# New slot tables for a graph-convolution layer on one NeuronCore, with 16 in place of 12 units emptied by VectorE

## The chip, the core and the metric

The kernel runs on one core of a Trainium2 chip. The metric is device time in microseconds (us) of one execution, the median of several runs. The engines are TensorE (PE in the profile, its weight loads PEld), VectorE (DVE), ScalarE (ACT), GpSimd (POOL) and SyncE (SP), which issues every DMA here.

## The reference, cut to what matters

```
x: (48 samples, 256 channels, 128 times, 17 joints)
inp_i  = conv1x1(x)                                   i = 0..2                 ("s1")
Af_i   = c3w . tanh(c1w.mean_t(x) - c2w.mean_t(x)) * alpha + A_i               ("projections", "topologies")
y      = relu(gbn_s * sum_i einsum(Af_i, inp_i) + gbn_b + x)                   ("s2", the graph product)
h_k    = relu(conv1x1(y)); out_k = temporal conv of h_k, 5 taps, dilation 1, 2 ("s3", "conv")
m      = maxpool_t(relu(conv1x1(y))); p = conv1x1(y)                           ("s3")
out    = relu(concat(out_0, out_1, m, p) + x)
```

All data are float32. The 1x1 convolutions and the temporal ones are made of three products of a high and a low part each (line 769, `three`); graph products, projections and topologies are plain float32 products.

## The kernel before, in words

The program is a software pipeline over the samples, written out by hand. Step n runs over 36 slots, q = 0 to 35. In slot q every engine does unit q of s1 for sample n+1 (six joint groups k of six blocks b, q = 6k + b; groups have three joints, the first has two), and beside it what the tables at the top (lines 65 to 97) put into slot q for sample n, and into slot q + 36 for sample n-1. So a table entry of 36 or more lies in the next step: `S3H_AT = (34, 37, ...)` puts chunk 0 of s3 into slot 34 and chunk 1 into slot 1 of the following step.

Each engine runs its own list in order. Within a slot TensorE does s1 of the unit, then `topologies` (`TOP_AT`), `s2` (`S2_AT`), `projections` (`PROJ_AT`), then s3 and conv. A unit of s1 is six matmuls into one of two PSUM banks (q % 2). Unit q + 2 needs that bank empty again: VectorE empties it if q is in `DVE_UNITS` (line 105), else ScalarE (`take_s1`, lines 454 and 647). It goes to one of two staging tiles by k % 2, from there by DMA to a scratch in device memory (`write_inp`, L314), and comes back turned, in eighths e, into a ring of three (`read_inp`, L332). `s2` of eighth e (64 matmuls) writes two banks ps_tr (e even) or ps_c (e odd), which ScalarE and VectorE copy to yT (`take_s2`, `S2_OUT`, lines 472 and 664). The five topologies use the ps_tr banks too and are copied by `take_top` (lines 460, 653).

VectorE turns yT in chunks k of 16 times (`turn_y`, line 678), adds x (`add_x`, line 685), and after ScalarE's relu and rounding (`y_high`, line 490) makes the low part (`y_low`, line 690). Only then TensorE may do s3 of that chunk. VectorE also rounds h (`h_high`, line 697), adds the plain branch (`plain`, line 701), the pooling (three long instructions, lines 712 to 723) and the convolutions (line 732). GpSimd makes the low part of x (`x_low`, line 398), that of h (line 416) and the running sum of x over time (`x_sum`, line 411), from which VectorE makes the mean (line 628). The projections (line 796) need the mean and the bank ps_tr1, emptied by VectorE of the eighth 6. VectorE then forms the differences (633, 635) and ScalarE the tanh (line 481, `TANH_AT`).

SyncE issues loads of x (L305), stores (L338, waits for both halves of the output), the writes and the reads; a load into a buffer waits for the store out of it.

Nothing is planned at run time: the tables set the order, semaphores alone hold an engine back.

## Time and profile before

| | us |
|---|---|
| runs | 3679.1, 3679.21, 3685.78 (median 3679.21) |
| the profiled execution | 3670.18 |
| its span, first to last instruction | 3668.4 |
| TensorE busy | 3537.8 (96%) |
| VectorE busy | 2742.0 (75%) |
| ScalarE busy | 2533.8 (69%) |
| GpSimd busy | 1345.0 (37%) |
| data DMA, share of 16 engines' span | 82% |

A busy TensorE is drawn somewhat long in such a profile, as matmuls are pipelined and their ends are modelled: of a matmul of 0.34 us the next starts after 0.17. Idle time of an engine that is not the bottleneck costs nothing. "Idle before" in square brackets names what ended the wait; "issue" is time in which the engine waited for nothing that the profile shows.

### The profile page before, as it was taken

Reading aid. Unit: us, or ns where it says so; the run is one execution under the profiler, and the core shown is the slowest. Engines: PE = TensorE matmul, PEld = TensorE weight load, DVE = VectorE, ACT = ScalarE, POOL = GpSimd, SP = SyncE. Lnnn points to the kernel's source line nnn. Section 1 sums busy time; section 2 is a strip of 40 time slices with the busy share of each in tenths; the row PEclk is TensorE's granted clock in tenths of the full one; section 3 lists DMA queues with packets and bytes.
Section 4 is the critical chain, followed back from the end, with each engine's and each line's share of the span. In section 5 each row is a group of like instructions: output and inputs, shape, how many; then the busy total and the mean of one; then the engine's idle time right before and its main releaser. Section 6 shows DMA issues by size and latency. Waiting matters only on the chain.

```text
span 3668.4 us, 108780 instructions
## 1 busy us (share of the span) xinstructions
PE 3537.8 (96%) x45792; PEld 3272.1 (89%) x45792; DVE 2742.0 (75%) x4591; ACT 2533.8 (69%) x4705; POOL 1345.0 (37%) x1012
## 2 busy tenths in 40 slices
PE   5999999999999999999999999999999999999996
PEld 5898998999999998999989999999899998999985
DVE  4677876777777777777778777777677777877787
ACT  3667776777767776777677767777677767776764
POOL 2343334333343334333433334333433343334331
PEclk9999999999999999999999999999999999999997
DMA  7888888888888888788888888788878888888873
GB/s 245 257 277 255 258 272 276 250 256 263 283 257 253 268 280 268 250 262 275 278 251 260 266 272 267 245 267 284 258 248 264 272 280 251 260 269 280 262 232 107
DMA packets 928530, 951.67 MB, mean 259 GB/s; under 512 B 20294, under 2 KB 657195, under 8 KB 928048
## 3 DMA queue, kind: packets, MB, share of 16 engines
q1 hardware_dynamic: 928048, 944.72, 82.0%
q8 instruction: 367, 6.01, 0.6%
q14 instruction: 115, 0.94, 0.1%
HBM read 511.71 MB, written 432.93 MB: 258 GB/s over the span
## 4 chain that ended last, share of the span: by engine, by line
PE 85%; DVE 10%; issue 2%; DMA 1%; SPq 1%; ACT 1%; POOL 0%; DVEq 0%; POOLq 0%; ACTq 0%
PE ps_inp L773 15%; PE ps_inp L775 13%; PE ps_inp L774 13%; PE ps_tr L831 5%; PE ps_tr L809 5%; PE ps_c L831 4%; PE ps_c L773 4%; PE ps_c L774 4%; PE ps_c L775 4%; PE ps_h L773 3%; PE ps_m L773 3%; PE ps_h L775 2%; PE ps_m L775 2%; PE ps_h L774 2%; PE ps_m L774 2%; DVE inp L647 2%
## 5 line engine op out<-in xcount | busy, mean ns | idle before, releaser
L773 PE MATMUL ps_inp<-x_high,rw_high 128*128 128x384 f32 (+1 forms) x3456 | 1176.3, 340 | 42.4 <-POOL x_low L398 33.3
L454 ACT ACTIVATE inp<-ps_inp,derived 128x384 f32<-128x384 f32 (+1 forms) x1152 | 643.6, 564 | 751.3 <-PE ps_inp L775 745.0
L775 PE MATMUL ps_inp<-x_high,rw_low 128*128 128x384 f32 (+1 forms) x3456 | 1135.3, 328 | 0.0
L774 PE MATMUL ps_inp<-x_low,rw_high 128*128 128x384 f32 (+1 forms) x3456 | 1134.1, 328 | 0.3 <-issue 0.3
L398 POOL TENSOR_TENSOR x_low<-x,x_high 128x768 fp32r<-128x768 f32 (+1 forms) x288 | 645.5, 2241 | 791.2 <-ACT x_high L445 791.2
L416 POOL TENSOR_TENSOR h_low<-h,h_high 128x272 fp32r<-128x272 f32 x384 | 258.2, 672 | 1508.1 <-DVE h_high L697 1508.1
L773 PEld LDWEIGHTS ps_inp<-x_high,rw_high 128*128 128x128 f32 x3456 | 651.7, 189 | 120.9 <-issue 74.4
L774 PEld LDWEIGHTS ps_inp<-x_low,rw_high 128*128 128x128 f32 x3456 | 653.5, 189 | 4.4 <-issue 4.4
L775 PEld LDWEIGHTS ps_inp<-x_high,rw_low 128*128 128x128 f32 x3456 | 651.6, 189 | 0.1
L502 ACT ACTIVATE h<-ps_h,derived 64x136 f32<-64x136 f32 x1536 | 565.0, 368 | 117.0 <-PE ps_h L775 102.3
L647 DVE TENSOR_SCALAR inp<-ps_inp,derived 128x384 f32<-128x384 f32 (+1 forms) x576 | 336.3, 584 | 347.1 <-PE ps_inp L775 334.4
L732 DVE TENSOR_TENSOR x<-ps_c,x 64x374 f32<-64x374 f32 (+1 forms) x576 | 307.3, 534 | 290.7 <-PE ps_c L775 282.4
L678 DVE STREAM_TRANSPOSE z<-yT 128x512 f32<-128x512 f32 x768 | 497.5, 684 | 2.0 <-DVE yT L664 0.2
L445 ACT ACTIVATE x_high<-x 128x768 fp32r<-128x768 f32 (+1 forms) x288 | 435.3, 1512 | 36.8 <-DMA x<-in_x 21.4
L411 POOL TENSOR_TENSOR x_sum<-x_sum,x 128x544 f32<-128x544 f32 x288 | 392.0, 1361 | 11.6
L685 DVE TENSOR_TENSOR z<-z,x 128x544 f32<-128x544 f32 x384 | 307.9, 822 | 4.9
L773 PE MATMUL ps_c<-h_high,w_high 128*128 128x374 f32 (+1 forms) x864 | 291.5, 337 | 10.3 <-POOL h_low L416 10.3
L774 PE MATMUL ps_c<-h_low,w_high 128*128 128x374 f32 (+1 forms) x864 | 286.8, 332 | 1.2 <-issue 1.2
L775 PE MATMUL ps_c<-h_high,w_low 128*128 128x374 f32 (+1 forms) x864 | 286.3, 331 | 0.1
L690 DVE SCALAR_TENSOR_TENSOR y_low<-z,y_high 128x544 fp32r<-128x544 f32 x384 | 268.0, 718 | 0.8 <-ACT y_high L490 0.7
L773 PE MATMUL ps_h<-y_high,w_high 128*128 128x272 f32 x768 | 237.1, 309 | 31.3 <-DVE y_low L690 26.9
L490 ACT ACTIVATE y_high<-z 128x544 fp32r<-128x544 f32 x384 | 248.1, 665 | 14.3 <-DVE z L685 13.1
(66 smaller groups left out, 5806.9 us busy)
## 6 DMA issues: line engine op xcount, KB each, us to landing
inpT<-inp_by_row SPq DMA_DIRECT2D x384, 1024.0 KB, 9.1
inp_by_row<-inp SPq DMA_DIRECT2D x480, 576.0 KB, 5.6
x<-in_x SPq DMA_DIRECT2D x96, 748.0 KB, 8.2
out<-x SPq DMA_DIRECT2D x96, 748.0 KB, 5.5
inp_by_row<-inp SPq DMA_DIRECT2D x96, 384.0 KB, 3.9
x<-in_x SPq DMA_DIRECT2D x48, 680.0 KB, 4.7
out<-x SPq DMA_DIRECT2D x48, 680.0 KB, 3.8
inp_by_row<-yT SPq DMA_DIRECT2D x6, 832.0 KB, 8.3
```

Source lines behind the costliest of these rows:

```text
L398: nc.gpsimd.tensor_tensor(chunk(xl[k % 2], k), by_joint(r, k), chunk(xh[k % 2], k).bitcast(F32), ALU.subtract).then_inc(xl_ready, 1)
L411: nc.gpsimd.tensor_tensor(acc[:, :, :], first, xb[r][:, :, (i + 1) * ACC:(i + 2) * ACC], ALU.add).then_inc(acc_step, 1)
L445: nc.scalar.activation(chunk(xh[k % 2], k), by_joint(r, k), ACT.Copy).then_inc(xh_ready, 1)
L454: nc.scalar.activation(staged(k, b), ps_s[q % 2][:, 0:vs * T].rearrange("c (v t) -> c v t", t=T), ACT.Identity, bias=der[:, D_IN + b:D_IN ...
L502: ins = nc.scalar.activation(in_rows(hf[k % 2][e * CH:(e + 1) * CH, br, :], br), steps_of(ps_h[rows, 0:YW], br, e), ACT.Relu, bias=der[row ...
L647: nc.vector.tensor_scalar(staged(k, b), ps_s[q % 2][:, 0:vs * T].rearrange("c (v t) -> c v t", t=T), der[:, D_IN + b:D_IN + b + 1], None, ...
L678: ins = nc.vector.transpose(z[k % 2][:, cb, :, :], yT[:, cb, k * TS:(k + 1) * TS, :])
L685: nc.vector.tensor_tensor(rows, rows, buf[:, :, chunk_cols(k)].rearrange("c b (t u) -> c b t u", u=V), ALU.add).then_inc(z_ready, 1)
L773: nc.tensor.matmul(out, w[0], a[0], start=first, stop=False)
L774: nc.tensor.matmul(out, w[0], a[1], start=False, stop=False)
L775: return nc.tensor.matmul(out, w[1], a[0], start=False, stop=last)
L831: ins = nc.tensor.matmul(banks[cb][QW * g:QW * g + V, i * T:(i + 1) * T], top[HB * cb:HB * cb + KC, :, QW * g + 4 * e + i], inpT[HB * cb:H ...
```

## The change

The tables that place the topologies, graph products, projections, tanh, mean, the y chain, s3, the convolutions, the copies, the stores, loads, splits, sums and reads get new entries. The number of units emptied by VectorE goes from 12 to 16. No instruction is added or removed in all; four takes of s1 per sample go from ScalarE to VectorE.

```
-TOP_AT = (0, 2, 2, 5, 9)
-TOP_OUT = (1, 2, 2, 5, 9)
-S2_AT = (11, 12, 15, 15, 21, 21, 24, 27)
-S2_OUT = (12, 12, 16, 16, 21, 22, 27, 27)
-PROJ_AT = 27
-TANH_AT = 28
-MEAN_AT = 26
+TOP_AT = (0, 2, 2, 4, 4)
+TOP_OUT = (1, 2, 3, 4, 7)
+S2_AT = (10, 11, 13, 15, 21, 21, 25, 26)
+S2_OUT = (11, 12, 15, 16, 21, 22, 26, 26)
+PROJ_AT = 26
+TANH_AT = 30
+MEAN_AT = 25
-YTR_AT = (28, 30, 33, 36, 37, 41, 42, 47)
-ADD_AT = (28, 32, 33, 37, 37, 42, 43, 47)
-YH_AT = (30, 35, 35, 38, 40, 45, 45, 49)
-YL_AT = (32, 36, 36, 38, 41, 45, 45, 49)
+YTR_AT = (28, 30, 33, 36, 37, 39, 42, 46)
+ADD_AT = (29, 32, 33, 37, 37, 43, 43, 47)
+YH_AT = (30, 35, 35, 38, 39, 45, 45, 48)
+YL_AT = (30, 36, 36, 38, 41, 45, 45, 49)
-S3M_AT = (34, 37, 38, 42, 44, 47, 49, 51)
-M_AT = (36, 36, 39, 43, 46, 47, 50, 52)
-HH_AT = (34, 38, 39, 43, 45, 48, 51, 57)
-PL_AT = (35, 36, 38, 41, 44, 47, 49, 53)
-HL_AT = (34, 38, 42, 43, 48, 48, 51, 54)
+S3M_AT = (34, 37, 38, 41, 44, 47, 49, 52)
+M_AT = (35, 36, 40, 43, 44, 47, 50, 51)
+HH_AT = (33, 38, 38, 43, 47, 48, 53, 55)
+PL_AT = (33, 36, 39, 41, 43, 48, 50, 52)
+HL_AT = (35, 37, 40, 45, 49, 49, 52, 55)
-CA0_AT = (44, 51, 59)
-CA1_AT = (41, 53, 58)
-OUTA_AT = (45, 54, 61)
-POOL_AT = (40, 50, 54)
-OUTB_AT = (43, 51, 60)
-STORE_AT = (46, 54, 61)
-LOAD_AT = (12, 21, 25)
-XH_AT = (32, 0, 6, 14, 19, 25)
-XL_AT = (34, 1, 12, 14, 24, 31)
-XSUM_AT = (14, 17, 23, 24, 24, 25, 27)
-READ_AT = (4, 4, 4, 12, 13, 17, 17, 21)
+CA0_AT = (43, 49, 58)
+CA1_AT = (43, 56, 59)
+OUTA_AT = (46, 57, 60)
+POOL_AT = (41, 48, 52)
+OUTB_AT = (46, 54, 56)
+STORE_AT = (48, 55, 59)
+LOAD_AT = (16, 23, 23)
+XH_AT = (33, 0, 6, 14, 19, 24)
+XL_AT = (35, 0, 12, 15, 25, 31)
+XSUM_AT = (16, 19, 24, 24, 25, 25, 25)
+READ_AT = (3, 3, 3, 10, 13, 14, 16, 19)
-DVE_UNITS = (0, 1, 4, 8, 13, 18, 22, 25, 26, 29, 32, 35)
+DVE_UNITS = (0, 1, 2, 4, 5, 13, 14, 15, 18, 19, 21, 22, 24, 29, 30, 33)
```

`S3H_AT`, `H_AT`, `CV0_AT` and `CV1_AT` stay: (34, 37, 38, 40, 43, 47, 49, 50), (34, 37, 38, 41, 44, 47, 49, 51), (45, 49, 58) and (42, 52, 59).

## Rows read from the trace of the kernel before

**Rows 1.** Windows: steps 1-46, end, a step's start (PE, PEld, DVE, ACT, POOL).

```profile
139.40:3559.20 3419.80, 3369.71 (x43887) 3121.54 (x43885) 2602.58 (x4372) 2422.10 (x4508) 1287.13 (x965) 1.00 0.84 264
3559.20:3668.40 109.20, 71.05 (x870) 62.18 (x868) 83.96 (x141) 55.02 (x115) 11.77 (x16) 0.83 0.37 124
...
1773.20:1783.20 10.00, 9.55 (x99) 8.71 (x98) 9.84 (x19) 8.14 (x17) 3.47 (x2) 1.00 0.31 87
```

**Rows 2.** Who waited for whom in steps 1 to 46 (us, times, longest).

```profile
PEld ps_inp L773 <- DVE inp L647: 21.9, 75, 0.6
...
PEld ps_h L773 <- DVE y_low L690: 20.1, 31, 0.8
...
PE ps_tr L796 <- DVE yT L664: 14.2, 45, 0.3
...
PE ps_c L831 <- issue: 12.5, 12, 2.0
...
PEld ps_inp L773 <- ACT inp L454: 4.8, 29, 0.2
```

**Rows 3.** Timeline of VectorE, slots 26 and 27 (start us, us).

```profile
1834.85 0.62 DVE L647 TENSOR_SCALAR inp<-ps_inp,derived 128x384 f32<-128x384 f32 x1 [0.36 <-PE ps_inp L775]
1835.38 1.14 DVE L628 TENSOR_REDUCE xm<-x_sum 128x34 f32<-128x544 f32 x1
1836.45 0.67 DVE L664 COPY yT<-ps_tr 113x512 f32<-113x512 f32 x1
```

**Rows 4.** Timeline of TensorE, slot 27.

```profile
1835.79 1.16 PE L831 MATMUL ps_c<-inpT,top 52*17 52x128 f32 x64
1837.27 0.82 PE L796 MATMUL ps_tr<-xm,c12T 128*96 128x17 f32 x8 [0.32 <-DVE yT L664]
```

**Rows 5.** Timeline of VectorE and of TensorE at a turn of steps, slots 0 and 1.

```profile
1775.90 1.35 DVE L690 SCALAR_TENSOR_TENSOR y_low<-z,y_high 128x544 fp32r<-128x544 f32 x2
...
1776.67 0.39 PE L773 MATMUL ps_h<-y_high,w_high 128*128 128x272 f32 x1 [0.45 <-DVE y_low L690]
```

**Rows 6.** Timeline of TensorE: first matmuls of units 30, 31, 33 and 34.

```profile
1840.11 0.34 PE L773 MATMUL ps_inp<-x_high,rw_high 128*128 128x384 f32 x1
...
1841.35 0.44 PE L773 MATMUL ps_inp<-x_high,rw_high 128*128 128x384 f32 x1
...
1843.65 0.34 PE L773 MATMUL ps_inp<-x_high,rw_high 128*128 128x384 f32 x1
...
1844.69 0.34 PE L773 MATMUL ps_inp<-x_high,rw_high 128*128 128x384 f32 x1
```

**Rows 7.** Timeline of ScalarE, slots 28 to 30.

```profile
1839.74 2.10 ACT L481 ACTIVATE tanh_blocks<-x_sum,derived 32x289 f32<-32x289 f32 x3
1841.86 0.58 ACT L454 ACTIVATE inp<-ps_inp,derived 128x384 f32<-128x384 f32 x1
```

**Rows 8.** Timeline of TensorE: first and last of ten halts after slot 15's pair.

```profile
328.29 0.27 PE L831 MATMUL ps_c<-inpT,top 52*17 52x128 f32 x1 [1.08 <-issue]
...
3303.59 0.45 PE L774 MATMUL ps_inp<-x_low,rw_high 128*128 128x384 f32 x1 [0.35 <-issue]
```

**Rows 9.** Timeline of VectorE, slots 32 and 33.

```profile
1844.45 0.71 DVE L690 SCALAR_TENSOR_TENSOR y_low<-z,y_high 128x544 fp32r<-128x544 f32 x1
1845.09 2.08 DVE L685 TENSOR_TENSOR z<-z,x 128x544 f32<-128x544 f32 x1
...
1848.41 0.73 DVE L685 TENSOR_TENSOR z<-z,x 128x544 f32<-128x544 f32 x1
```

**Rows 10.** Groups of VectorE by form (busy us, mean ns; idle before).

```profile
L647 DVE TENSOR_SCALAR inp<-ps_inp,derived 128x256 f32<-128x256 f32 x144 | 69.7, 484 | 15.9 <-PE ps_inp L775 10.7 <-issue 0.7
```

**Rows 11.** Timelines of VectorE and TensorE: copy of topology 1; what follows unit 4.

```profile
1781.83 0.69 DVE L653 COPY top<-ps_tr 116x512 f32<-116x512 f32 x1
...
1783.99 0.29 PE L773 MATMUL ps_h<-y_high,w_high 128*128 128x272 f32 x1
```

**Rows 12.** Timeline of SyncE's queue: the last load of a step.

```profile
1838.43 0.37 SPq L305 DMA_DIRECT2D x<-in_x  x1
```

**Rows 13.** DMA issues: KB each, median us from issue to landing.

```profile
inp_by_row<-inp SPq DMA_DIRECT2D x480, 576.0 KB, 5.6
```

**Rows 14.** Timeline of GpSimd, slot 34 of the same step.

```profile
1844.56 2.01 POOL L398 TENSOR_TENSOR x_low<-x,x_high 128x512 fp32r<-128x512 f32 x1 [7.29 <-ACT x_high L445]
```

## The prediction, made before the changed kernel ran

> **What bounds the kernel now.** I first read the busy shares by windows. Steps 1 to 46 take 3419.8 us, so 74.34 us a step, and TensorE is busy for 3369.7 of them, 98.5%; VectorE is busy for 76%, ScalarE for 71% [rows 1]. The end behind them takes 109.2 us, in which no s1 is left to fill waits [rows 1]. So TensorE sets the pace. The change takes no matmul away; it can only win back what TensorE loses between matmuls, and the drawn idle time, 3419.8 - 3369.7 = 50 us, is less than that loss: a matmul is followed long before its drawn end, so the first part of a halt is drawn as busy, and the first matmul after a halt is drawn longer.
>
> Then the list of waits. Four places carry nearly all of it: the projections wait for VectorE's copy out of ps_tr, s3 for `y_low`, s1 for a take by VectorE or ScalarE, and the graph product on ps_c halts with nothing named [rows 2]. The timelines give the length of each:
>
> T1, projections, once a step. VectorE takes unit 26, forms the mean (1.14 us) and only then copies eighth 6, done at 1836.45 + 0.67 = 1837.12 [rows 3]. The last graph product began at 1835.79 and its 64 matmuls pass in about 1.08; the projections could start at 1836.87 and start at 1837.27 [rows 4], 0.40 late. 46 x 0.40 = 18 us; the wait row alone gives 14.2 [rows 2].
>
> T2, the turn of the step. s3 of chunk 1 stands behind VectorE's `y_low` of that chunk [rows 5]. The row of waits gives 20.1 us in 31 cases [rows 2]. I take 20 for it.
>
> T3, units 30 to 34. A unit costs 1844.69 - 1843.65 = 1.04 us. From unit 30 to 31 it is 1.24, from 31 to 33 2.30 [rows 6]: 0.20 + 0.22 = 0.42 us lost, and the matmul after the halt is drawn with 0.44 in place of 0.34 us. The take of unit 29 stood behind `add_x` of chunk 0, that of unit 30 behind the tanh (2.10 us, then 0.58) [rows 7]. 46 x 0.42 = 19 us; the two wait rows give 26.7 [rows 2].
>
> T4, halts after two graph products in a row. The tables have two such pairs, in slots 15 and 21. After the pair of slot 15 TensorE halts in ten of the steps 3 to 43, 9.3 us idle together, first 1.08, last 0.35 [rows 8], and the matmul before each hides up to 0.27 more: 12 us. The halts carry no releaser; I read them as TensorE running out of fetched instructions, since such a pair is 256 instructions (matmuls and weight loads) in 2.2 us and nothing else issues so fast. Whatever it is, it follows the pair.
>
> The Trainium skill, "Runtime: NRT & Kernel Launch", section "Instruction fetch mechanics", says that fetching ahead is hidden because instructions issue more slowly than the buffer fills, and that crossing a block costs next to nothing. By that rule T4 has another cause, and splitting the pair would bring nothing: the sum below would be 12 us smaller. The halts of rows 8 speak against it here.
>
> **The change part by part, per step.**
>
> Projections. The graph product of eighth 6 goes from slot 24 to 25, that of 7 and the projections from 27 to 26, the mean from 26 to 25. VectorE's order becomes: take 24, mean, eighth 6, eighth 7. Units 25 and 26 go to ScalarE. The mean (1.14) now lies beside unit 26 and the product of eighth 6 (1.04 + 1.08) and no longer between that product and the projections. Copy 6 (0.67) has unit 26 and product 7 (1.04 + 1.08) to hide behind, 1.4 us of room if the mean is done by then; I reckon with half of it. What is late next is the running sum on GpSimd: six `x_sum` and an `x_low` now stand behind h_low 7, before five and one; one more is 1.4 us. But `h_high` 7, which releases it, goes from slot 21 to 19, two units (2.1 us) earlier. T1 goes: -18.
>
> The turn. From unit 32 to `y_low` 1 VectorE did: take 32, `y_low` 0, `add_x` 1, `turn_y` 2, `add_x` 2, `h_high` 0, take 35, `plain` 0, take 0. Now it is `add_x` 1, take 33, `turn_y` 2, `add_x` 2, `h_high` 0, `plain` 0, take 0: two takes less and one more, and `y_low` 0 done before: 0.62 + 0.71 = 1.3 us less [rows 3, 9]. That covers the 0.45 idle of rows 5. New is that ScalarE takes unit 35 before `y_high` 1; unit 35 is full about when the step turns, so `y_high` 1 ends some 1.3 us into the step, `y_low` 1 at 2.0, and s3 needs it at 2.5. T2 goes: -20.
>
> Units 29 to 33. Take 29 now precedes `add_x` 0 (0.73 us, more than the 0.20 it was late); unit 30 is VectorE's, so nothing waits for the tanh but ScalarE's unit 31: behind take 28 stand the tanh 2.1 and `y_high` 0.65, then take 31 (0.58), 3.3 us, where unit 33 follows the end of unit 28 by four units, 4.2 us. T3 goes: -19. Take 30 ends only about 0.1 us before unit 32 needs it, so I put 0.1 us a step back.
>
> Graph products. Eighth 2 moves from slot 15 to 13; only slot 21 keeps a pair. Topologies 3 and 4 become a pair, but of 16 and 4 matmuls, against 64 and 64. T4 goes: -12. The pair in slot 21 and its halts stay.
>
> The four takes. VectorE gets 2.2 us more a step (two of 0.48 and two of 0.62 [rows 3, 10]), at most 101 us in all, ScalarE about as much less. I cost them at nothing: over the step VectorE goes from 76% to 80% of a shorter step. The cover is thinnest in the first 10 us, where it is busy for 9.84 [rows 1] and now has unit 2 more before the copy of topology 1, which topology 3 needs. Topology 3 itself comes a slot earlier. The copy ended at 1781.83 + 0.69, 9.3 into its step; with 0.48 more and the 1.3 us won at the turn it is 8.5. Topology 3 now follows unit 4, which ended at 1783.99 [rows 11], 10.8 into the step and 10.1 without the halt at the turn. That leaves 1.6 us; what VectorE waits for on its way (`plain` 1 wants s3 of its chunk) may take one of it. In slot 21 ScalarE does `outA` 1 before eighth 5, whose copy then ends about 0.1 us before conv 0 of window 2 needs the bank: 0.1 us a step back.
>
> DMA. All loads but the first of a step go to slot 23, behind the last store, and the write of group 3's second half (slot 24) queues behind them. In the kernel before, the last load was issued at 1838.43 [rows 12], that is 65.2 into its step; now it would be some 62, the write then lands after 5.6 us [rows 13], at 68, and VectorE's take 33 needs it at 69.5. Nothing, bounded at 1 us a step if it lands late.
>
> Ends. The first steps and the 109 us at the end are waits of one chain on the next; the tables move these by an entry or two either way: 0, bounded by 4 us on both sides.
>
> Sum: -(18 + 20 + 19 + 12) + 46 x 0.2 = -69 + 9 = -60 us. Bounds of the sum: at most 20 + 24 + 27 + 19 = 90 if each stall with its restart goes, and +45 if the takes fall on the path (below). The profiled execution took 3670.2, so 3610 for one like it. The median of the runs is 9.0 us above the profiled one, so the forecast is 3619 us.
>
> **The rivals.**
>
> B. Only T1, T4 and half of T3 are won. `add_x` 1 took 2.08 us at 1845.09 [rows 9] while GpSimd's `x_low` 0 ran from 1844.56 for 2.01 [rows 14]; alone it takes 0.73 [rows 9]. If in the new order `add_x` 2 meets `x_low` 0 (slot 35, issued near 69.5 into the step, with `add_x` 2 near 71.4) it is 1.3 us longer, all that the turn won, and T2 stays: 3619 + 20 + 10 = 3649. For it: only 0.2 us between the end of `x_low` and that start. Against: the collision needs ScalarE's `x_high` 0 to be later than I reckon.
>
> The Trainium skill, "SBUF — State Buffer", section "SBUF: two separate sides", says that a VectorE instruction with two SBUF inputs and a GpSimd one that reads SBUF lock each other out for the whole instruction. The two rows agree: 2.08 us ends 0.6 after `x_low` does, one `add_x` later. By it the collision costs at most the rest of `x_low` at that moment.
>
> C, the other side: VectorE becomes the bound in slots 0 to 9. Its first 10 us hold 0.16 us of idle [rows 1]; units 2 and 5 add 2 x 0.48 there. It decides from the point where the copy of topology 1 ends after TensorE has reached topology 3: then the whole 0.97 us is on the path, 46 x 0.97 = 45 us, and T2 and T3, which are VectorE's lateness too, are not won: 3679 + 45 - 18 - 12 = 3694. For it: the only stretch of the step without slack gets work. Against: T2 shows that it is late there because of what stood before the turn.
>
> D. The write behind the loads lands after take 33 wants it, 0.8 us a step: 3619 + 37 = 3656. For it: the stores and loads bunch; against: 1.5 us of margin.
>
> E. The stalls move rather than go, as every step has several waits just under the surface: 3679.
>
> **How the numbers follow.** A 0.50 (own range 3598 to 3642), B 0.17, D 0.08, E 0.09, C 0.16. About 0.2% or 7 us is what a measurement tells from no change. Faster by more: A, B, D: 0.75. Same: E, 0.09. Slower: C, 0.16. The range takes in A with its larger bound, B, D and E: 3596 to 3682; C lies outside.
>
> **What would show it.** T1: the projections' wait for the copy out of ps_tr (14.2) is near zero, and the copy of eighth 6 no longer follows the mean directly. T2: no row of TensorE waiting for `y_low` over 5 us. T3: units 30 to 34 at 1.04 us each. T4: halts without releaser only after slot 21. A step takes 73.0 us, and VectorE's busy time grows by about 100. Wrong would be: TensorE waiting for topology copies or takes in slots 2 to 6 (C), `add_x` over 1 us with `x_low` beside it (B), takes waiting for a DMA (D).

## The result, and the profile after

The changed kernel takes 3589.22 us (median of 4 runs, 3585.9 to 3591.93) against 3682.2 for the kernel before in the same comparison (3679.1 to 3685.78): a ratio of 0.9751, 95% interval 0.9737 to 0.9766. It is 93 us faster. The forecast was 3619 us with a range of 3596 to 3682; the time lies 7 us below the range. The direction was forecast, and the gain was under-estimated, 60 for 93.

Busy times over the whole execution and the shares of the chain that ended last, kernel after:

```profile
PE 3503.9 (98%) x45792; PEld 3274.9 (91%) x45792; DVE 2801.2 (78%) x4783; ACT 2484.1 (69%) x4513; POOL 1314.1 (37%) x1012
...
PE 95%; DVE 1%; SPq 1%; DMA 1%; issue 1%; POOL 0%; ACT 0%; DVEq 0%; POOLq 0%; ACTq 0%
...
L685 DVE TENSOR_TENSOR z<-z,x 128x544 f32<-128x544 f32 x384 | 265.0, 710 | 3.4
```

Before, the chain lay on TensorE for 85% and on VectorE for 10%. Now it hardly leaves TensorE. The last line is VectorE's `add_x`, which took this before:

```profile
L685 DVE TENSOR_TENSOR z<-z,x 128x544 f32<-128x544 f32 x384 | 307.9, 822 | 4.9
```

Its mean fell from 822 to 710 ns, 43 us in all, and this is why VectorE's busy time grew by 59 us and not by the 105 us of its additional takes.

The windows, kernel after (us; then busy us and instructions of PE, PEld, DVE, ACT, POOL; granted clock; DMA share; GB/s), answering to the first two of [rows 1]:

```profile
135.67:3482.92 3347.25, 3336.22 (x43887) 3123.07 (x43885) 2658.00 (x4554) 2376.26 (x4324) 1257.80 (x965) 1.00 0.87 270
3482.92:3590.10 107.18, 71.89 (x870) 63.57 (x868) 82.78 (x140) 55.54 (x116) 10.58 (x16) 0.81 0.38 127
```

A step takes 3347.25 / 46 = 72.77 us, before 74.34: 72.5 us less over the 46 steps. What stands before them is 3.7 us shorter (139.40 to 135.67) and the end 2.0 (109.20 to 107.18). Together the span is 78.3 us shorter, 3668.4 to 3590.1. TensorE's drawn idle time in the steps fell from 50.1 to 11.0 us. The profiled execution took 3591.9.

The waits of steps 1 to 46, kernel after (us in total, times, longest), answering to [rows 2]:

```profile
DVE xm L628 <- POOL x_sum L411: 47.3, 42, 1.3
...
DVE y_low L690 <- ACT y_high L490: 17.3, 46, 0.4
...
PEld ps_inp L773 <- DVE inp L647: 7.2, 45, 0.2
PE ps_c L831 <- issue: 6.4, 7, 1.6
```

There is no row left of TensorE waiting for `y_low` (20.1 before), for the copy out of ps_tr ahead of the projections (14.2), or for a take by ScalarE (4.8). The halts on ps_c went from 12.5 to 6.4. One wait per step is left for VectorE's takes, 45 times 0.16. What is new stands on VectorE: the mean waits for GpSimd's running sum and `y_low` for ScalarE's `y_high`, which costs nothing as long as TensorE does not wait behind it.

The timeline around the projections shows that (start us, us), first VectorE and then TensorE, kernel after, answering to [rows 3, 4]:

```profile
1794.70 0.62 DVE L647 TENSOR_SCALAR inp<-ps_inp,derived 128x384 f32<-128x384 f32 x1
1795.48 1.16 DVE L628 TENSOR_REDUCE xm<-x_sum 128x34 f32<-128x544 f32 x1 [0.16 <-POOL x_sum L411]
...
1796.83 0.69 DVE L664 COPY yT<-ps_tr 113x512 f32<-113x512 f32 x1 [0.18 <-PE ps_tr L831]
```

```profile
1797.92 1.16 PE L831 MATMUL ps_c<-inpT,top 52*17 52x128 f32 x64
...
1799.01 0.85 PE L796 MATMUL ps_tr<-xm,c12T 128*96 128x17 f32 x8
```

Copy 6 ends at 1797.52, before product 7 has begun; the projections follow that product after 1.09 us, without a wait for VectorE. Before they came after 1.48.

The takes and `add_x` behind them, VectorE and then TensorE's first matmuls of units 30 to 34, kernel after, answering to [rows 6, 9]:

```profile
1803.78 0.72 DVE L685 TENSOR_TENSOR z<-z,x 128x544 f32<-128x544 f32 x1
1804.41 0.61 DVE L647 TENSOR_SCALAR inp<-ps_inp,derived 128x384 f32<-128x384 f32 x1
1805.38 0.72 DVE L690 SCALAR_TENSOR_TENSOR y_low<-z,y_high 128x544 fp32r<-128x544 f32 x1 [0.36 <-ACT y_high L490]
...
1807.35 0.73 DVE L685 TENSOR_TENSOR z<-z,x 128x544 f32<-128x544 f32 x1
```

```profile
1802.97 0.34 PE L773 MATMUL ps_inp<-x_high,rw_high 128*128 128x384 f32 x1
...
1804.02 0.34 PE L773 MATMUL ps_inp<-x_high,rw_high 128*128 128x384 f32 x1
...
1805.08 0.44 PE L773 MATMUL ps_inp<-x_high,rw_high 128*128 128x384 f32 x1
...
1806.22 0.34 PE L773 MATMUL ps_inp<-x_high,rw_high 128*128 128x384 f32 x1
...
1807.26 0.34 PE L773 MATMUL ps_inp<-x_high,rw_high 128*128 128x384 f32 x1
```

The pitches are 1.05, 1.06, 1.14 and 1.04 where units 30 to 33 took 1.24 + 2.30 for three. The 0.10 left is unit 32, which waits for take 30: that take ends at 1804.41 + 0.61 = 1805.02. `add_x` 1 now takes 0.73 us (2.08 before), as it starts at 1807.35, ahead of GpSimd's `x_low` 0 at 1808.11.

**Where the 78.3 us came from.** I laid the starts of TensorE's matmuls over each other step by step and compared each distance with that of an undisturbed passage. Per step the losses were and are:

```
                                   before   after   x 46 (us)
projections                         0.42     0.00    -19
turn of the step (s3, chunk 1)      0.46     0.00    -21
units 30 to 33                      0.42     0.11    -14
after the product(s) of slot 15/13  0.37     0.05    -15
after the pair of slot 21           0.36     0.35      0
elsewhere                           0.28     0.35     +3
step without any loss              72.06    71.91     -7
ahead of the steps, and the end                       -6
```

From the start of the product to that of the projections it is 1.49 us in the mean before and 1.11 now; by this alone the first line is 0.38, or 17 us. The seventh line is a term that the forecast did not have, and it is the net of two. Topologies 3 and 4 now follow each other: their two groups pass in 1.23 us where they took 1.37 apart, and with the units and s3 matmuls beside them, which start late by about 0.1 us at each change of kind, the two take 1.43 us a step where they took 1.77, 0.34 less. Against this the opened pair of graph products costs one more change each way: where nothing halts its two products and the matmuls beside them take 2.58 us a step, 2.35 as a pair, 0.24 more. The number of groups of small matmuls, ten a step, is the same in both kernels.

### The profile page after: what moved, and what is told of

Same layout as the page of the kernel before. It is cut to its first block, busy times and chain, and to the rows that moved or that the text cites. A ratio compares the mean times of both kernels' runs of the same rounds, so it can differ in the third digit from the quotient of the medians.

```text
span 3590.1 us, 108734 instructions
## 1 busy us (share of the span) xinstructions
PE 3503.9 (98%) x45792; PEld 3274.9 (91%) x45792; DVE 2801.2 (78%) x4783; ACT 2484.1 (69%) x4513; POOL 1314.1 (37%) x1012
## 4 chain that ended last, share of the span: by engine, by line
PE 95%; DVE 1%; SPq 1%; DMA 1%; issue 1%; POOL 0%; ACT 0%; DVEq 0%; POOLq 0%; ACTq 0%
PE ps_inp L773 17%; PE ps_inp L774 16%; PE ps_inp L775 16%; PE ps_c L831 6%; PE ps_tr L831 6%; PE ps_tr L809 5%; PE ps_c L774 4%; PE ps_c L773 4%; PE ps_c L775 4%; PE ps_h L773 4%; PE ps_m L773 3%; PE ps_h L775 3%; PE ps_m L775 3%; PE ps_h L774 3%; PE ps_m L774 3%; PE ps_tr L796 1%
## 5 line engine op out<-in xcount | busy, mean ns | idle before, releaser
L773 PE MATMUL ps_inp<-x_high,rw_high 128*128 128x384 f32 (+1 forms) x3456 | 1169.8, 338 | 38.7 <-POOL x_low L398 33.9
L454 ACT ACTIVATE inp<-ps_inp,derived 128x384 f32<-128x384 f32 (+1 forms) x960 | 550.5, 574 | 607.7 <-PE ps_inp L775 603.5
L398 POOL TENSOR_TENSOR x_low<-x,x_high 128x768 fp32r<-128x768 f32 (+1 forms) x288 | 614.3, 2133 | 908.8 <-ACT x_high L445 908.8
L773 PEld LDWEIGHTS ps_inp<-x_high,rw_high 128*128 128x128 f32 x3456 | 651.6, 189 | 98.0 <-issue 79.6
L647 DVE TENSOR_SCALAR inp<-ps_inp,derived 128x384 f32<-128x384 f32 (+1 forms) x768 | 441.6, 575 | 305.6 <-PE ps_inp L775 280.6
L732 DVE TENSOR_TENSOR x<-ps_c,x 64x374 f32<-64x374 f32 (+1 forms) x576 | 307.2, 533 | 188.6 <-PE ps_c L775 181.7
L509 ACT ACTIVATE pool_in<-ps_m,derived 64x272 f32<-64x272 f32 x384 | 184.6, 481 | 154.1 <-PE ps_m L775 150.3
L773 PE MATMUL ps_c<-h_high,w_high 128*128 128x374 f32 (+1 forms) x864 | 285.9, 331 | 4.1 <-POOL h_low L416 3.4
L690 DVE SCALAR_TENSOR_TENSOR y_low<-z,y_high 128x544 fp32r<-128x544 f32 x384 | 268.1, 719 | 20.8 <-ACT y_high L490 19.2
L685 DVE TENSOR_TENSOR z<-z,x 128x544 f32<-128x544 f32 x384 | 265.0, 710 | 3.4
```

The source lines that it names most:

```text
L398: nc.gpsimd.tensor_tensor(chunk(xl[k % 2], k), by_joint(r, k), chunk(xh[k % 2], k).bitcast(F32), ALU.subtract).then_inc(xl_ready, 1)
L454: nc.scalar.activation(staged(k, b), ps_s[q % 2][:, 0:vs * T].rearrange("c (v t) -> c v t", t=T), ACT.Identity, bias=der[:, D_IN + b:D_IN ...
L647: nc.vector.tensor_scalar(staged(k, b), ps_s[q % 2][:, 0:vs * T].rearrange("c (v t) -> c v t", t=T), der[:, D_IN + b:D_IN + b + 1], None, ...
L732: ins = nc.vector.tensor_tensor(steps_of(xj, br, o), in_rows(ps_c[br][o * CH:(o + 1) * CH, 0:n], br), steps_of(xj, br, o), ALU.add)
L773: nc.tensor.matmul(out, w[0], a[0], start=first, stop=False)
```

## The experiments

Fifteen runs follow, two of them repeats of the kernels before and after. Times are medians; each is compared with runs of the kernel before on its own chip, whose medians were 3681.0, 3680.7, 3678.4 and 3678.9 us.

**before_again.** The kernel before, unchanged.

> The kernel before, unchanged, profiled once more. It asks why the profiled execution of before took 3670 us and the others 3679 to 3686. Theory R: executions differ in how often the turn of the step is late (x_low 0 on GpSimd beside add_x 1) and in the halts after pairs of graph products; a profile that takes about 3682 us shows 10 to 15 us more in those two waits. Rival Q: the profiled execution is always faster than the timed ones by about 10 us; then this one takes about 3670 again and the two waits are as in rows 2.

It took 3680.96 us, ratio 1.0 (0.9991 to 1.001). Its profiled execution took 3679.1, so 8.9 us more than the one from which the forecast was made, with 74.51 us a step. Its halts without a releaser, whole execution:

```profile
PE ps_c L831 <- issue: 13.7, 10, 2.7
...
PE ps_inp L773 <- issue: 4.6, 3, 2.5
```

Its wait for `y_low` is the same as in the first profile (38.0 us against 36.8, whole execution), and the loss per step by starts of matmuls is 2.51 against 2.31. The first profile had 12.5 and 3.8 us in the two rows above. The rest of a halt is drawn as busy: slots 21 to 23, behind the second pair, took 8.85 us a step and 8.68 in the first profile, and slot 15 the same in both (4.47 and 4.45). So what scatters from execution to execution is mostly the halts, here those of slot 21. The execution of 3670.2 us on which the sum rested was one with few of them.

**units_only.** The kernel before with the changed kernel's 16 units for VectorE.

```
-DVE_UNITS = (0, 1, 4, 8, 13, 18, 22, 25, 26, 29, 32, 35)
+DVE_UNITS = (0, 1, 2, 4, 5, 13, 14, 15, 18, 19, 21, 22, 24, 29, 30, 33)
```

> Before with the 16 units of VectorE alone, all other tables as before. Theory A: the takes are not the cost, their place is. Unit 26 no longer stands before the mean (0.62 us, more than the 0.40 that the projections were late), units 32 and 35 no longer before y_low 1, unit 30 no longer behind the tanh on ScalarE: the projections' wait and most of the turn's wait go, 40 to 55 us faster, near 3635. Rival C of the prediction: VectorE's 2.2 us more a step fall on its full stretch in slots 0 to 9: 3694 or more.

4086.42 us, ratio 1.1098 (1.1083 to 1.1113): 405 us slower. The timeline of VectorE in slots 14 to 16, with GpSimd's row and TensorE's:

```profile
1759.33 2.28 POOL L398 TENSOR_TENSOR x_low<-x,x_high 128x768 fp32r<-128x768 f32 x1 [3.44 <-ACT x_high L445]
1759.41 0.62 DVE L647 TENSOR_SCALAR inp<-ps_inp,derived 128x384 f32<-128x384 f32 x1 [2.13 <-PE ps_inp L775]
1759.94 2.46 DVE L712 TENSOR_TENSOR pool_in<-pool_in 64x748 f32<-64x748 f32 x1
1762.44 1.95 DVE L720 TENSOR_TENSOR pool_in<-pool_in 64x748 f32<-64x748 f32 x1
...
1766.07 1.09 DVE L732 TENSOR_TENSOR x<-ps_c,x 64x374 f32<-64x374 f32 x2
...
1767.26 1.95 PE L831 MATMUL ps_c<-inpT,top 52*17 52x128 f32 x64 [5.00 <-DVE x L732]
```

The take of unit 14 stands in VectorE's order ahead of the pooling and waits 2.13 us for its unit. The pooling, late now, starts under GpSimd's `x_low`: 2.46 us, and 0.93 where nothing of GpSimd's lies beside it. Behind the pooling stand the adds of the convolution, and the graph product needs the bank that they read. TensorE stands for 5 us in each step, 232 us in all by the row `PE ps_c L831 <- DVE x L732`. A part of the rest is its clock, in windows of the same stretch:

```profile
1764.00:1766.00 2.00, 0.00 (x0) 0.00 (x0) 1.97 (x4) 0.56 (x1) 0.00 (x0) 0.81 1.10 328
1766.00:1768.00 2.00, 0.74 (x32) 0.77 (x40) 1.84 (x4) 0.36 (x1) 1.78 (x2) 0.50 0.89 333
...
1770.00:1772.00 2.00, 2.00 (x9) 2.00 (x9) 0.46 (x2) 0.00 (x0) 0.00 (x0) 0.50 0.62 119
1772.00:1774.00 2.00, 2.00 (x13) 2.00 (x12) 0.00 (x0) 1.38 (x3) 0.00 (x0) 0.98 0.98 348
```

TensorE had been idle since 1762.3 when the granted clock fell to 0.50, its level of 1.2 GHz; it worked at it until about 1772, and the group of 64 matmuls is drawn with 1.95 us in place of 1.16. What it did from 1767.26 to 1772.37, the product, six matmuls of s3 and a unit, took 5.1 us; in the kernel before the same row of work passes in 3.0. So the lower clock cost another 2.1 us beyond the wait, and the two make up 7.1 of the 8.8 us a step that were lost. Most of what is left is a wait for VectorE's takes (`PE ps_inp L773 <- DVE inp L647`, 98.4 us in all, 2.1 a step).

The Trainium skill, "SBUF — State Buffer", section "SBUF: two separate sides", says that of a VectorE instruction with two SBUF inputs and a GpSimd instruction that reads SBUF, the one that starts first keeps the shared port for its whole length. The trace agrees: 1759.94 + 2.46 = 1762.40 is 0.79 us behind the end of `x_low` (1761.61), near the 0.93 of an undisturbed step of the pooling.

**after_units12.** The converse: the changed kernel with the former 12 units.

```
-DVE_UNITS = (0, 1, 2, 4, 5, 13, 14, 15, 18, 19, 21, 22, 24, 29, 30, 33)
+DVE_UNITS = (0, 1, 4, 8, 13, 18, 22, 25, 26, 29, 32, 35)
```

> The changed kernel with the old 12 units of VectorE. Theory: the new slots and the new units do much the same thing at the turn and at the projections; with the old units take 32 and 35 stand before y_low 1 again and take 26 before copy 6, ScalarE gets unit 30 ahead of the tanh. 5 to 25 us slower than the changed kernel, 3595 to 3615. Rival: the slots alone carry the gain, 3590; other rival: the slots were made for 16 units and lose more than half of the gain without them, 3640.

4033.83 us, ratio 1.0963 (1.0948 to 1.0979), so 444 us slower than the changed kernel. VectorE and TensorE in slots 8 to 10:

```profile
1725.37 2.24 DVE L732 TENSOR_TENSOR x<-ps_c,x 64x374 f32<-64x374 f32 x4 [2.02 <-PE ps_c L775]
1727.64 0.62 DVE L647 TENSOR_SCALAR inp<-ps_inp,derived 128x384 f32<-128x384 f32 x1
...
1728.31 0.69 PE L773 MATMUL ps_inp<-x_high,rw_high 128*128 128x384 f32 x1 [2.98 <-DVE inp L647]
```

Take 8 stands behind four adds that wait for the convolution in slot 9, and the unit that needs take 8's bank waits 3 us. The two runs together say that neither the 16 units nor the new slots, taken whole, are worth anything by themselves: each set is bound to the other by the order of the queue.

**proj_only.** The products of eighths 6 and 7, the projections and the mean moved as in the change, in the kernel before.

```
-S2_AT = (11, 12, 15, 15, 21, 21, 24, 27)
-S2_OUT = (12, 12, 16, 16, 21, 22, 27, 27)
-PROJ_AT = 27
-MEAN_AT = 26
+S2_AT = (11, 12, 15, 15, 21, 21, 25, 26)
+S2_OUT = (12, 12, 16, 16, 21, 22, 26, 26)
+PROJ_AT = 26
+MEAN_AT = 25
```

> Before with eighths 6 and 7, the projections and the mean moved as in the change (slots 25 and 26; mean in 25), the rest as before. Theory T1: the projections no longer wait for VectorE's copy, 17 to 18 us faster, near 3664; the wait row of 14.2 us goes near zero. Rival: unit 26 still stands before copy 6 on VectorE and the read of eighth 7 has 1.2 us less margin, so the wait only changes its name: 3682.

3761.99 us, ratio 1.0219 (1.0204 to 1.0235): 81 us slower. Here the running sum is late, VectorE in the upper rows and TensorE in the last:

```profile
1654.64 1.13 DVE L628 TENSOR_REDUCE xm<-x_sum 128x34 f32<-128x544 f32 x1 [1.89 <-POOL x_sum L411]
1655.70 0.60 DVE L647 TENSOR_SCALAR inp<-ps_inp,derived 128x384 f32<-128x384 f32 x1
1656.23 0.67 DVE L664 COPY yT<-ps_tr 113x512 f32<-113x512 f32 x1
...
1657.04 0.82 PE L796 MATMUL ps_tr<-xm,c12T 128*96 128x17 f32 x8 [1.59 <-DVE yT L664]
```

The mean waits 1.89 us, the take and the copy behind it are late by that, and the projections wait 1.59 us: 60.2 us over the run. In the changed kernel the mean does not hold up the projections; the next run tests whether an earlier `h_high` 7, which lets the running sum start earlier, and a take less are enough for that.

**proj_full.** The same with the other edits that it needs: chunk 7's h at slot 55, and units 25 and 26 from VectorE, unit 24 to it.

```
-HH_AT = (34, 38, 39, 43, 45, 48, 51, 57)
-HL_AT = (34, 38, 42, 43, 48, 48, 51, 54)
-DVE_UNITS = (0, 1, 4, 8, 13, 18, 22, 25, 26, 29, 32, 35)
+HH_AT = (34, 38, 39, 43, 45, 48, 51, 55)
+HL_AT = (34, 38, 42, 43, 48, 48, 51, 55)
+DVE_UNITS = (0, 1, 4, 8, 13, 18, 22, 24, 29, 32, 35)
```

> Before with T1 made whole: eighths 6 and 7, projections and mean moved as in the run that was 80 us slower, and with them h_high 7 (two slots earlier) and h_low 7, so that the running sum on GpSimd ends earlier, and unit 24 for VectorE in place of 25 and 26, so that no take stands between mean and copy 6. Theory: the running sum and the take were what made that run slow; now T1 is won, 15 to 20 us faster than before, near 3663, and the projections' wait is near zero. Rival: moving the block itself costs (the read of eighth 7 lands late, or ScalarE with two more takes is late): 3690 or more.

3677.46 us, ratio 0.9989 (0.9974 to 1.0004): no change that can be measured. The projections' wait is gone (only `PEld ps_tr L796 <- issue: 9.3, 47, 0.2` is left, the changing of matmul kinds), yet nothing is won, since two other rows grew; whole execution:

```profile
PE ps_c L831 <- issue: 26.7, 22, 2.7
...
PEld ps_inp L773 <- ACT inp L454: 26.3, 55, 1.8
```

The first was 13.7 in before_again; eleven of its halts now lie in the product of eighth 7. The second was 10.3 before: ScalarE has one take more and its tanh unmoved. Slots 24 to 28 pass in 8.52 us in the median where they took 8.86, so the projections' 0.34 us are won there, and the halts in slot 26 take 0.29 of them back in the mean.

**addx_only.** One entry: `add_x` of chunk 1 a slot earlier.

```
-ADD_AT = (28, 32, 33, 37, 37, 42, 43, 47)
+ADD_AT = (28, 31, 33, 37, 37, 42, 43, 47)
```

> Before with add_x 1 one slot earlier (31 in place of 32), nothing else. Theory T2 by the lock: add_x 1 then runs some 2 us before x_low 0 of GpSimd and takes 0.73 us in place of 1.49 in the mean; the turn of the step is no longer late: 15 to 21 us faster, near 3664, and the wait of s3 for y_low falls from 20 to under 3 us. Rival: the turn is late because of the two takes and y_low 0 ahead of it, not because of the collision; then add_x 1 gets short but under 8 us are won.

3659.85 us, ratio 0.9937 (0.9925 to 0.995): 21 us faster. The wait for `y_low` over the whole run, 36.8 us in 39 cases before:

```profile
PEld ps_h L773 <- DVE y_low L690: 22.1, 13, 6.0
```

`add_x` 1 is out from under GpSimd's `x_low` 0 and takes 0.73 us, not 1.49 in the mean, and the turn hardly waits. That is T2 alone, at the 20 us that the sum gave it. (Most of the rest of the row lies in the first steps and the end.)

The entry does two things at once, and no run separates them. It shortens `add_x` 1 by 0.76 us in the mean, and it lets VectorE do it in time that was idle before, ahead of take 32, kernel before:

```profile
1843.92 0.62 DVE L647 TENSOR_SCALAR inp<-ps_inp,derived 128x384 f32<-128x384 f32 x1 [1.42 <-PE ps_inp L775]
```

That idle time falls from 1.41 to 0.65 us a step. So the 21 us are the worth of the moved entry, and how much of it the shorter instruction brought is not shown.

**t3_only.** `add_x` 0 behind take 29, tanh at slot 30, unit 30 for unit 32.

```
-ADD_AT = (28, 32, 33, 37, 37, 42, 43, 47)
-TANH_AT = 28
-DVE_UNITS = (0, 1, 4, 8, 13, 18, 22, 25, 26, 29, 32, 35)
+ADD_AT = (29, 32, 33, 37, 37, 42, 43, 47)
+TANH_AT = 30
+DVE_UNITS = (0, 1, 4, 8, 13, 18, 22, 25, 26, 29, 30, 35)
```

> Before with add_x 0 behind take 29 (slot 29), the tanh two slots later (30), and unit 30 for VectorE in place of 32. Theory T3: units 30 to 34 pass at 1.04 us or nearly, 12 to 19 us; and add_x 1 now comes before x_low 0, so the turn is won too, another 15 to 20: 30 to 38 us faster, near 3648. Rival: the tanh two slots later makes ScalarE late for unit 31 and y_high 0, and the gain is under 10.

3644.05 us, ratio 0.9903 (0.9885 to 0.992): 34 us faster. Units 30 to 32 pass at 1.05 us, unit 32 to 33 at 1.14, as in the changed kernel. The turn is won as well (`PEld ps_h L773 <- DVE y_low L690: 19.7, 13, 5.2`), though `add_x` 2 now meets `x_low` 0 and takes 1.46 us in the mean. So the mechanism of rival B does occur here and costs nothing; VectorE has a take less before the turn.

**proj_t3.** proj_full and t3_only together (units 24, 29, 30 and 35 for 25, 26, 29, 32 and 35), to see whether the gains add up.

> Before with both sets of edits at once: projections and mean moved with h_high 7, h_low 7 and unit 24 (alone 1 us faster), and add_x 0, tanh and unit 30 (alone 34 us faster). If they add up: 35 us faster, near 3644. Theory of the head start: what the first set wins at the projections is eaten by units 31 to 33, which wait for ScalarE and VectorE there; with the second set those no longer wait, so the first set's 18 us come out: 50 us faster, near 3628. If halts without releaser in eighth 7 stay at 11 steps, some 10 us of that are missing.

3650.16 us, ratio 0.992 (0.9907 to 0.9934): 29 us faster, not more than t3_only alone. Twelve halts stand in the product of eighth 7 again (`PE ps_c L831 <- issue: 21.1, 20, 2.5`). My reading of proj_full, that its takes on ScalarE had used up the gain, falls with it: with those takes in order the halts remain.

**pair_only.** Only the product of eighth 2 is moved from the pair in slot 15 to slot 13.

```
-S2_AT = (11, 12, 15, 15, 21, 21, 24, 27)
+S2_AT = (11, 12, 13, 15, 21, 21, 24, 27)
```

> Before with the graph product of eighth 2 in slot 13 in place of 15, so that no pair is left in slot 15; nothing else. Theory T4: the halts without releaser after that pair go, 12 to 17 us faster, near 3667, those after the pair of slot 21 stay. Rival (fetching is hidden, the halts have another cause such as a clock or a memory pause at that time): they come at other places, under 5 us.

3708.5 us, ratio 1.0068 (1.0048 to 1.0088): 28 us slower. The halts behind a pair in slot 15 are gone, and another wait has come in the same slot, ahead of the product of eighth 3, which now follows its unit directly, with its cause in VectorE's row:

```profile
1597.23 1.10 DVE L732 TENSOR_TENSOR x<-ps_c,x 64x374 f32<-64x374 f32 x2
...
1598.43 1.15 PE L831 MATMUL ps_c<-inpT,top 52*17 52x128 f32 x64 [0.51 <-issue]
```

The product wants its bank 0.5 us before VectorE has emptied it with the adds of convolution 0, window 1; the row names "issue", 48 times in the run for 27.2 us, but the adds end at 1598.33 and the product starts 0.1 later. In the change `CA0_AT` goes from 51 to 49, and this wait does not arise.

**after_pair_back.** The converse: the changed kernel with eighth 2 back at slot 15.

```
-S2_AT = (10, 11, 13, 15, 21, 21, 25, 26)
-S2_OUT = (11, 12, 15, 16, 21, 22, 26, 26)
+S2_AT = (10, 11, 15, 15, 21, 21, 25, 26)
+S2_OUT = (11, 12, 16, 16, 21, 22, 26, 26)
```

> The changed kernel with eighth 2 back in slot 15 (copies in 16), so the pair is there again. Theory T4: halts come back after slot 15, 12 to 17 us slower than the changed kernel, near 3604. Rival: no more than 3 us, near 3590.

3608.89 us, ratio 0.9803 (0.9789 to 0.9818): 20 us of the gain are lost. By the idle time of halts without a releaser it is 11 (21.7 us against 10.9, whole executions):

```profile
PE ps_c L831 <- issue: 15.2, 14, 2.6
...
PEld ps_h L773 <- DVE y_low L690: 25.9, 52, 5.6
```

The second row, 15.4 us in 6 cases in the changed kernel, shows that the later copy of eighth 2 also makes s3 wait for a `y_low`. But not all of the 11 stands at the pair that was put back. By the starts of matmuls, in steps: halts in slot 15 cost 11 us more, slots 21 to 23, which this run leaves alone, 9 more, the wait for `y_low` in slot 14 takes 7, and one change of kind less gives 11 back. That is some 16 of the 20 us, in this one profile.

**after_split.** The changed kernel with the other pair opened too: eighth 4 at slot 19.

```
-S2_AT = (10, 11, 13, 15, 21, 21, 25, 26)
+S2_AT = (10, 11, 13, 15, 19, 21, 25, 26)
```

> The changed kernel with the graph product of eighth 4 in slot 19 in place of 21 (its copies stay in 21), so that no pair is left at all. Theory T4: the last halts without releaser go, about 0.35 us a step, 16 us: near 3573. Rival: the halts move to another product or conv 1 of window 1 is not added in time for eighth 5: 3585 to 3595.

3598.95 us, ratio 0.9777 (0.9764 to 0.979): 10 us slower than the changed kernel. Halts remain (`PE ps_c L831 <- issue: 6.5, 11, 1.1`), and a lone product costs one more change of matmul kind, 0.23 us a step over slots 19 to 21 in the median. A wait ahead of the convolution in slot 22 has come besides (`PEld ps_c L773 <- issue: 11.3, 37, 1.0`, in the changed kernel 1.2 in 2 cases). So "two products in a row" is not the whole condition of a halt.

**after_again and after_addx.** The changed kernel once more, and with `add_x` 0 before take 29.

```
-ADD_AT = (29, 32, 33, 37, 37, 43, 43, 47)
+ADD_AT = (28, 32, 33, 37, 37, 43, 43, 47)
```

> The changed kernel, unchanged, beside the kernel before in one job and profiled again. The ratio should be 0.975 again, some 92 us. It settles how much of the difference to the forecast is the profiled execution of before: on the chip's other executions before takes 3681, not 3670. If its profiled execution shows the same 0.9 us of loss a step, the gain per step is 1.6 us and the rest, some 15 us, is the scatter of the halts in before.

> The changed kernel with add_x 0 one slot earlier (28), so that it stands before take 29 in VectorE's list, where VectorE now idles 1.4 us. Take 30 then ends earlier and unit 32 need not wait: 0.1 us a step, 5 us, near 3584. Rival: unit 32 is held by something else, no change.

After_again took 3588.98 us, ratio 0.9749 (0.973 to 0.9767), with 72.72 us a step: the first measurement stands. After_addx took 3583.1, ratio 0.9738 (0.9717 to 0.9759). Its step is 72.60, and the row of takes (7.2 us, 45 times) is gone: take 30 is no longer behind `add_x` 0. These 0.1 us a step are the give-back that the forecast had put at unit 32. The row and the step show it; the times alone, with intervals that overlap, would not.

**addx_pair11 and addx_pair26.** After_addx with a pair where it might be cheap: eighths 0 and 1 in slot 11, or 6 and 7 in slot 26.

```
-S2_AT = (10, 11, 13, 15, 21, 21, 25, 26)
+S2_AT = (11, 11, 13, 15, 21, 21, 25, 26)    (addx_pair11)
+S2_AT = (10, 11, 13, 15, 21, 21, 26, 26)    (addx_pair26)
```

> The changed kernel with add_x 0 in slot 28 and eighth 0 in slot 11 in place of 10, beside eighth 1: one pair more, one change less between the two kinds of matmul (each costs about 0.2 us in the pitch of units). If halts come wherever two products stand together, 0.3 us a step more, less the 0.2: 0 to 10 us slower than with add_x 0 alone (3583). If they need the busier DMA of slots 13 to 22 as well, 9 us faster, near 3574.

> The changed kernel with add_x 0 in slot 28 and eighth 6 in slot 26 in place of 25, beside eighth 7 and the projections. The copy of eighth 6 (0.68 us) then has only product 7 (1.08) to hide behind, which is enough. Saves one change of kind, 0.2 us a step, 9 us; a pair in a stage of stores and loads should bring halts of 0.3 us a step, 14 us: 0 to 10 us slower than 3583. Without halts: near 3574.

Addx_pair11 took 3567.5 us (3561.4 to 3571.11), ratio 0.9694 (0.9679 to 0.9709): 22 us faster than the changed kernel, and the fastest of all. Addx_pair26 took 3581.51, ratio 0.9737 (0.9723 to 0.9751), no better than after_addx. Both save a change of kinds; in slot 11 the halts are two, of 0.9 us together, in slot 26 four of 3.3. Of the 0.36 us a step between after_addx and addx_pair11 the change saved is 0.25 (slots 10 and 11 in the median, 6.20 and 5.95); the rest are fewer halts in slots 13 and 21. Windows over slot 11 and slot 26 of addx_pair11, the second without a pair there:

```profile
1529.00:1534.00 5.00, 5.00 (x146) 4.41 (x145) 4.47 (x8) 3.96 (x7) 1.30 (x1) 1.00 0.40 119
...
1563.00:1568.00 5.00, 5.00 (x148) 4.10 (x147) 2.90 (x4) 3.03 (x5) 3.92 (x3) 1.00 1.08 368
```

The DMA engines are busy for 0.40 of the first and for all of the second. The same contrast stood in the kernel before: 1.01 at slot 21's pair and 1.09 at slot 15's, both of which halt. It is not the whole of it: in the changed kernel the share in slot 21 is 0.69 in the mean of the steps, and its pair halts eight times.

## Why the prediction was right and wrong

Two steps failed, and together they are the 30 us by which the forecast lay too high. The sum was 18 us short, by terms put at nothing (the regrouped topologies, looked at only for halts, and the ends) or at their cautious value. The step from the sum to the forecast lost 12: it took one execution as the base and the terms, and the median as the level. The four terms themselves had the right places; of T4 the cost was left out.

**T1, the projections (-18).** The wait went, as forecast, worth 17 to 19 us by the starts of matmuls; the cover that was named (the running sum on GpSimd) is indeed what comes last now: `x_sum` 6 ends 58.1 us into the step and the mean starts at 58.2, so the margin is nothing. What is not shown is that this step is a gain by itself. Done alone it lost 81 us, and with what it needs it changed nothing.

**T2, the turn (-20).** Right in size and place: 21 us by the starts of matmuls, 21 by addx_only. `add_x` 1 under `x_low` 0 and what stood before it in VectorE's queue made the turn late, in shares that no run tells apart; the prediction counted only 1.3 us of saved takes and `y_low` and saw the lock as a danger (rival B), not as something that the change would remove. Its mechanism showed up in t3_only without a price.

**T3, units 30 to 34 (-19, with +4.6 given back).** 14 us net, as summed. Units 30 to 32 pass at 1.05, and the late one is unit 32, as said.

**T4, the halts (-12).** The halts behind slots 15 and 13 cost 15 us less in the second profile, and putting the pair back brings 11 us of them back. But the term has no cost for opening the pair: one more change of kind each way, 0.24 us a step or 11 us, which eats most of it at that place. That after_pair_back still lost 20 us lies in the new wait for `y_low` and in more halts in slots 21 to 23. Those may hang together with the pair in slot 15: in the eight profiles that have it slots 21 to 23 took 8.66 to 8.87 us a step, in the six without it 8.47 to 8.68, of 8.3 without halts. That is an association. The reading "they follow the pair" is too short: halts stay where a pair was opened (after_split), arise with single products (proj_full, proj_t3) and stay away from a pair (addx_pair11).

**What the sum did not have.** The profiled execution came out at 3591.9 where the sum gave 3610. The 18 us are: 7 us of changes between kinds of matmul, of which the prediction had neither side (topologies 3 and 4 in one group, 15 us won, which it had looked at only for halts; the opened pair, 11 us lost; the two do not quite add up to the 7 of the table); the ends, 5.7 us, outside the +-4 put for them; the give-back of 0.1 us a step at convolution 0 of window 2, 4.6 us, which did not come; T4 3, T1 and T2 1 each; less 3 us elsewhere; rounding takes the last one. Small terms, nearly all of one sign, were left out or put at their cautious value, and two larger ones of opposite sign were not seen at all.

**The step from the sum to the forecast.** This is the other 12 of the 30 us. The prediction added 9.0 us because the median of the runs was so far above the profiled execution. But that execution (3670.2) was at the low end of what this kernel does: 52 later runs of it had medians of 3678.4 to 3681.0 and a lowest of 3668.2. The profiled execution of the changed kernel, in turn, lay 2.7 above its median. The offset belonged to one execution, and mostly to its halts (before_again), and does not carry over. Subtracting the sum from the median gives the same 3619; the error is that the terms were read from an execution with few halts. With before_again and after_again as the pair the steps differ by 1.79 us and not by 1.57, 10 us more over the run. Why the change also lessens the halts of slot 21, which it does not touch, is not shown.

**The takes, "at nothing, at most 101 us".** At nothing is right for the change as a whole; as a bound the 101 is false: units_only lost 405 us with the same four takes. The bound was their busy time, whereas a take in a queue that is served in order costs what everything behind it waits while it waits for its unit, with the lock and the lower clock on top. Rival C, with 45 us for a late VectorE, had the same fault.

**C** did not occur: no row of TensorE waiting for a copy of a topology in the steps. **D** hardly did: the write for take 33 landed 69.06 us into the step in the mean, and the take started at 69.98. The margin was 0.9 and not 1.5, and four of VectorE's takes waited for a write, 2.2 us in all. **E** fell. Of the signs named, the step was to take 73.0 us (72.77), no row of `y_low` was to be over 5 (none is left), VectorE was to be busy 100 us more (59, for the shorter `add_x`).

**The halts: where they come is shown, what delays them is not.** They come back at the same place of the program. The first matmul after a halt, behind matmul 26547 of the program (the first is 0), in four executions of two kernels (before, before_again, after, after_again):

```profile
2124.02 0.34 PE L773 MATMUL ps_inp<-x_high,rw_high 128*128 128x384 f32 x1 [1.92 <-issue]
```

```profile
2130.09 0.34 PE L773 MATMUL ps_inp<-x_high,rw_high 128*128 128x384 f32 x1 [2.45 <-issue]
```

```profile
2081.23 0.38 PE L773 MATMUL ps_inp<-x_high,rw_high 128*128 128x384 f32 x1 [1.92 <-issue]
```

```profile
2078.71 0.33 PE L773 MATMUL ps_inp<-x_high,rw_high 128*128 128x384 f32 x1 [1.27 <-issue]
```

The place has a rule. TensorE has 93,979 instructions in the trace (45,792 matmuls, as many weight loads, the rest semaphores), which are 367 blocks of 256, and queue q8 has 367 packets of 16 KB. From step 1 on the four executions have 65 halts without a releaser of over 0.25 us. The two in the end behind the steps aside, all stand at the same position within a block, at its instruction 193 or 194 as the trace counts them; by chance it would be one or none. The first halts of the kernel before stand behind matmuls 3471, 6340, 7463 and 10332: the distances 2869, 1123 and 2869 are 23, 9 and 23 blocks. And each of the 63 ends 2.2 to 2.8 us after the start of a packet of q8. So such a halt is TensorE at the edge of a block, waiting for the next one, and the later the packet started, the longer it is: T4's reading, instructions that run out, was right.

What makes a packet start late is open. The halts stand in or behind dense groups (64 matmuls and 64 weight loads in 1.1 us), mostly where the DMA engines are full; no run changed the place of a packet alone. In slot 26 the same 29 blocks end in proj_full, in proj_t3 and in the changed kernel, 18 of them in the second half of the product or behind it. The packets for these 18 start 2.9 and 3.4 us behind the edge of the block before in proj_full and proj_t3, and 1.8 and 1.9 in after and after_again (medians). That is why eighth 7 halts there and hardly here, as far as the traces go; which transfer is in the way they do not say.

The Trainium skill, "Runtime: NRT & Kernel Launch", section "Instruction fetch mechanics", says that TensorE's instructions come in blocks of 16 KiB, 256 instructions, and that crossing into a new one is mostly hidden. The count and the size agree with the 367 packets of 16 KB here. That the crossing is hidden holds for most of the 367, not for the twelve to twenty halts an execution of up to 2.7 us. The prediction gave the rule no weight in its sum, and the 11 to 15 us of halts measured behind slots 15 and 13 bear that out.

## What to carry to other kernels

Where engines serve their queues in order, price a moved instruction by what stands behind it while it waits, not by its own length; tables of slots are one object, and halves of a good change can each cost ten per cent. Take the base of a forecast from several executions: carry the median, and ask which of the stalls that you remove make it scatter. Count what a regrouping does to changes between kinds of matmul, in both directions, when you open a group and when you join two; and try dense groups where the DMA engines have room.

## What the runs showed of the hardware

A change between these units and the small products costs about 0.1 us each way. In the kernel after, a unit that is followed by another passes in 1.05 us; unit 26, between two graph products, starts with the row below and the product behind it starts at 1797.92, 1.24 later, 0.1 of it drawn in its first matmul (0.44 for 0.34):

```profile
1796.68 0.44 PE L773 MATMUL ps_inp<-x_high,rw_high 128*128 128x384 f32 x1
```

At 0.2 to 0.25 us a step, one such place is 9 to 11 us of this kernel, more than a measurement needs to tell it. Pairing slot 11, which saves such a place, brought 16 us (after_addx to addx_pair11, 72.60 to 72.24 us a step), 9 to 11 of them in slots 10 and 11.

GpSimd and VectorE lock each other out for whole instructions: `add_x` 0.73 or 2.08, the pooling 0.93 or 2.46. One entry that lifts a single such collision, and fills idle time with it, was worth 21 us.

A halt of TensorE of 5 us costs more than itself: the granted clock fell to 0.50 within it and came back only after 4.7 us of work, which cost 2.1 us more.

TensorE's halts without a releaser come, but for two small ones, at the edges of its blocks of 256 instructions, and end 2.2 to 2.8 us after the packet of the instruction queue starts. Such halts were 11 to 22 us of these four executions.
